# Scores for the row maxima: one product of 512 columns for two heads, with the second layer's selections all on VectorE and a new placing of the last stage's work

### What does this kernel compute?

```python
def _L0_attn_ref(x, Wq, Wk, Wv):             # first layer: one key and value head for all 16 query heads
    dist = jnp.einsum('bhqd,bkd->bhqk', q, k) * scale
    dist = jax.nn.softmax(dist, axis=-1)
    att = jnp.einsum('bhqk,bkd->bhqd', dist, v)
...
def _attn(x, Wq, bq, Wk, bk, Wv, bv, Wo, bo):   # second layer: causal, the 32 largest scores of each row
    scores = jnp.where(causal, neg_inf, scores)
    vals, idx = jax.lax.top_k(scores, K_S)      # K_S = 32
    masked = jnp.put_along_axis(jnp.full_like(scores, -jnp.inf), idx, vals, axis=-1, inplace=False)
    attn = jax.nn.softmax(masked, axis=-1)
    out = jnp.einsum('bhqk,bhkd->bhqd', attn, v)
...
# _L0_ffn_ref: a shared expert of 512 and 15 routed ones of 256, exact gelu, gates of the 3 largest
# _L1_ffn_ref: 8 experts of 512, the 2 largest of each token, silu(gate) * up, then down
x = x + s * g        # after each layer: s the attention, g = silu(FFN)
```

### What was edited?

`scores0` made a head's scores by two products of 256 columns, one for each half of the queries, into the two halves of a bank. Now a bank holds the scores of one half of the queries against the keys of two heads: one product of 512 columns, whose moving operand is two of the four key tiles, side by side. `max0` writes its two maxima for two heads and one half, where they were for one head and two halves. The number of banks and maxima is the same. `POOL_SELECTS` is empty, so VectorE makes the selections of the 14 frames in X too. In G the second FFN is spread over 28 frames instead of 26, and the next frame's scores are issued at slot 4 of 8 instead of 3. Three smaller placings: the first F of chunk 1 has 14 tiles without a search instead of 13, one projection goes from tile 18 to 16, and `ATT1_AT` from 0.1 to 0.15.

```diff
-F0_TILES = 13
+F0_TILES = 14
...
-FFN_FROM, FFN_FRAMES = 6, 26
-
-
-SCORES_AT = dict(F=0.6, X=0.75, G=0.45)
+FFN_FROM, FFN_FRAMES = 6, 28
+
+
+SCORES_AT = dict(F=0.6, X=0.75, G=0.6)
...
-ATT1_AT, Y1_AT = (2, 0.1), (3, 0.0)
+ATT1_AT, Y1_AT = (2, 0.15), (3, 0.0)
...
-Q0_TILE, K0_TILE, V0_TILE = (18, 20, 22, 25), 27, 31
+Q0_TILE, K0_TILE, V0_TILE = (16, 20, 22, 25), 27, 31
...
-POOL_SELECTS = "X"
+POOL_SELECTS = ""
...
                 def scores0(c, u):
                     for h in (2 * u, 2 * u + 1):
+
                         o = score_bank(c, "M", h)
-                        g, s, j = head0(h)
-                        for q in range(2):
-                            t = s * SEQ + q * P
-                            last = nc.tensor.matmul(o[:, q * SEQ:(q + 1) * SEQ], q0[:, j, t:t + P],
-                                                    kg[g][:, s * SEQ:(s + 1) * SEQ], start=True, stop=True)
-                        last.then_inc(scored0, 1)
+                        j, groups = pair_heads(u)
+                        s = u // COLS0
+                        t = s * SEQ + h % 2 * P
+                        keys = gate[:, groups[0]:groups[0] + 2, s * SEQ:(s + 1) * SEQ].bitcast(F32R)
+                        nc.tensor.matmul(o.rearrange("p (g k) -> p g k", k=SEQ), q0[:, j, t:t + P], keys,
+                                         start=True, stop=True).then_inc(scored0, 1)
...
-                        g = 2 * (u % 2) + h % 2
-                        nc.vector.reduce_max(mx0[:, u // 2 % 2, :, 32 * g + R_MAX],
-                                             ps[:, slot_at["M", h] % 3, :].rearrange("p (q k) -> p q k", k=SEQ), AX_X
+                        pair = mx0[:, u // 2 % 2, h % 2, :].rearrange("p (g r) -> p g r", g=NG)[:, 2 * (u % 2):2 * (u % 2) + 2, R_MAX]
+                        nc.vector.reduce_max(pair, ps[:, slot_at["M", h] % 3, :].rearrange("p (g k) -> p g k", k=SEQ), AX_X
                                              ).then_inc(row_max, 1)
```

### What does the profiler show before the change?

One profiled execution on the slowest core, in us unless ns is written; L12 is line 12 of the kernel. 1 busy time (PEld: TensorE's weight loads), 2 busy tenths in 40 slices (PEclk: granted clock), 3 DMA queues, 4 the chain that ended last, 5 costly groups with the idle time before them and its releaser, 6 DMA issues.

```text
span 1959.3 us, 36210 instructions
## 1 busy us (share of the span) xinstructions
PE 1604.6 (82%) x11358; PEld 1081.1 (55%) x11358; DVE 1457.0 (74%) x6699; ACT 1336.5 (68%) x2552; POOL 914.1 (47%) x851
## 2 busy tenths in 40 slices
PE   4699988988898898898898889866999899996333
PEld 4455556655556556556555555644666566664222
DVE  5224878987977888987886888789687766778574
ACT  2356877876876886885786787645787778885443
POOL 2351743642562472382364256222565556553673
PEclk9899999999998999998999999956999999996555
DMA  4231121121130220121112112001122222210111
GB/s 159 56 128 34 53 94 29 51 101 23 40 118 6 49 94 34 45 87 49 34 50 97 23 45 113 5 9 52 60 89 69 76 76 74 78 50 21 40 46 31
DMA packets 42912, 116.92 MB, mean 60 GB/s; under 512 B 7425, under 2 KB 16402, under 8 KB 41938
## 3 DMA queue, kind: packets, MB, share of 16 engines
q1 hardware_dynamic: 27312, 74.87, 11.9%
q0 software_dynamic: 12928, 38.55, 6.2%
q10 hardware_dynamic: 2482, 1.19, 0.2%
HBM read 102.00 MB, written 46.66 MB: 76 GB/s over the span
## 4 chain that ended last, share of the span: by engine, by line
PE 36%; DVE 19%; issue 14%; POOL 14%; ACT 12%; DMA 0%; DVEq 0%; ACTq 0%; POOLq 0%
PE ps L821 6%; DVE xr L1348 6%; POOL hb L1615 5%; DVE top L1341 5%; PE ps L809 5%; DVE mx L1316 4%; ACT e L1133 3%; PE ps L893 3%; PE ps L931 3%; PE ps L833 3%; PE ps L881 2%; POOL w L1702 2%; POOL slots_x L1690 2%; ACT L1133 2%; PE ps L917 2%
## 5 line engine op out<-in xcount | busy, mean ns | idle before, releaser
L1615 POOL TENSOR_TENSOR hb<-hb,gate 128x512 f32<-128x512 f32 x240 | 309.1, 1298 | 235.1 <-ACT hb L1095 234.1
L1348 DVE MATCH_REPLACE8 xr<-top,xr 128x96 f32<-128x96 f32 (+6 forms) x1344 | 402.8, 307 | 0.0
L1341 DVE MAX8 top<-xr 128x8 f32<-128x96 f32 (+6 forms) x1344 | 356.1, 311 | 8.2 <-DVE att L1393 7.0
L809 PE MATMUL ps<-hb,w 128*128 128x512 f32 x544 | 278.5, 601 | 0.0
L1316 DVE TENSOR_REDUCE mx<-ps 128x2 f32<-128x512 f32 x256 | 163.6, 687 | 149.5 <-PE ps L881 145.2
L1739 POOL TENSOR_TENSOR q<-full,high 128x256 fp32r<-128x256 f32 x64 | 47.4, 740 | 444.6 <-ACT high L1188 440.9
L1095 ACT ACTIVATE hb<-ps,b 128x512 f32<-128x512 f32 x272 | 181.9, 683 | 58.7 <-PE ps L802 57.4
L1355 DVE SCALAR_TENSOR_TENSOR e<-xr,e 128x448 f32<-128x448 f32 (+1 forms) x164 | 134.8, 822 | 105.3 <-ACT e L1133 102.5
L800 PE MATMUL ps<-xhi,w1hi 128*128 128x512 f32 x272 | 175.3, 644 | 15.6 <-ACT hb L1095 8.2
L1133 ACT ACTIVATE e<-ps,nm 128x32 f32<-128x32 f32 (+7 forms) x512 | 149.6, 388 | 22.9 <-DVE xr L1348 21.9
L902 PE MATMUL ps<-ident,e 128*128 128x128 f32 x768 | 134.0, 304 | 29.8 <-DVE e L1355 21.8
(11 more groups left out here) (245 smaller groups left out, 3913.1 us busy)
## 6 DMA issues: line engine op xcount, KB each, us to landing
gate<-gates_t SPq DMA_DIRECT2D x120, 256.0 KB, 3.2
raw<-in_w_dram SPq DMA_DIRECT2D x1, 2176.0 KB, 13.8
w<-in_w_dram SPq DMA_DIRECT2D x1, 2176.0 KB, 18.0
xall<-in_x_dram SPq DMA_DIRECT2D x4, 512.0 KB, 7.0
out_dram<-xall SPq DMA_DIRECT2D x8, 256.0 KB, 2.3
slots_x<-g,idx POOLq DMA_INDIRECT x64
w<-slots_y,slots POOLq DMA_INDIRECT x64, 2.6
wq<-in_wq_dram ACTq DMA_DIRECT2D x2, 256.0 KB
```

The lines of the kernel that those rows point to most:

```text
L809: nc.tensor.matmul(ACC, w2[:, t, :], hb[:, t % HB, :], start=(t == 0), stop=False).then_inc(down_done, 1)
L1341: nc.vector.max(top, src).then_inc(top_found, 1)
L1348: nc.vector.match_replace(rest, top, src, TAKEN).then_inc(top_taken, 1)
L1615: nc.gpsimd.tensor_tensor(h, h, gate[:, e % 4, :], ALU.mult).then_inc(gated, 1)
```

### What were the times without the change?

| | before |
|---|---|
| time, median of 3 runs | 1955.5 us (1947.17 to 1958.32) |
| profiled execution: its time, span | 1961.06 us, 1959.3 us |
| mean granted TensorE clock | 0.899 |
| TensorE products busy | 1604.6 us, 82% |
| TensorE weight loads | 1081.1 us, 55% |
| VectorE | 1457.0 us, 74% |
| ScalarE | 1336.5 us, 68% |
| GpSimd | 914.1 us, 47% |
| chain that ended last | PE 36%, DVE 19%, issue 14%, POOL 14%, ACT 12% |

### Faster or slower?

The kernel needs nearly the same time, 0.29% more.

The changed kernel took 1959.06 us, median of 20 runs (1954.16 to 1962.65); the kernel before took 1954.07 us, median of 20 runs. The ratio is 1.0029, 95% interval 1.0018 to 1.0040: some 6 us slower, where 21 us faster was forecast. The two profiled executions took 1961.06 us (before) and 1960.68 us (changed), so the trace of before is 7 us above its median, and differences of a few us between two traces have to be read with care.

What follows compares the result with a forecast made beforehand. It took TensorE and VectorE to share the path in X, TensorE to bound G's FFN part, and nothing to be full at G's end; -10 + 8 - 3 - 17 + 1 = -21 us, to about 1934 us, range 1908 to 1957.

Steps and rivals of the forecast that it cites:

- The spread over 28 frames: Stage G: two frames leave the end, saving about 30 us, and add some 12 us under TensorE's limit: minus 17 us.
- The later scores: Stage G: later scores, taken together with the first frame with 14 tiles, as plus 1 us.
- The products of 512 columns: Scores: 0.08 us saved for each of 256 banks, 20 us of TensorE, half counted: minus 10 us.
- The selections on VectorE: Mostly stage X: 28 selections add 23 us to VectorE, counted plus 8 us; numerators ready sooner, minus 3 us.
- The strongest other side named in the forecast: X passes on all 23 us of selections; G's end stays bound by GpSimd's gathers: 1966 us; slower given 0.09.
- The small placings: First frame with 14 tiles, taken together with the later scores, as plus 1 us.

### Why the prediction of 21 us faster was wrong

The changed kernel is 0.29% slower (0.18 to 0.40), about 6 us, because of the two placings in the last stage taken together. The second FFN over 28 frames instead of 26 measured 0.9997 of the time before when changed alone, the next frame's scores at slot 4 instead of 3 measured 1.0003 alone, and the two together 1.0070 (1.0045 to 1.0095), 9 to 19 us. In the whole change, putting the scores back at slot 3 moved the ratio from 1.0029 to 0.9986, 8 us.

That the loss hangs on the order of TensorE's work was shown by changing the order alone: with both placings, but the scores issued ahead of the FFN step of their slot, the ratio was 1.0006 (0.9989 to 1.0024) instead of 1.0070. Over the 28 frames with FFN the pair cost no idle time on TensorE but clock: against the spread alone it was idle for 50.7 us instead of 50.4 and busy for 399.6 us instead of 389.3 with the same products, at a granted clock of 0.93 instead of 0.96. With the order changed it was busy for 395.4 us at 0.95.

One place in the traces shows how such a loss comes about. Once a frame ScalarE switches its table to the exponential and back: 1.28 us, 1.65 us for six exponentials, 1.28 us, and only then comes the activation that empties a bank for the next FFN product. TensorE stands at that product. With the scores at slot 3 they fill part of the wait and 0.93 us are left of it; at slot 4, behind the FFN product, TensorE idles 2.32 us. Over the 5 us that followed the granted clock was 0.66, with a part of the time at 1.2 GHz, and four products took 3.49 us instead of 1.96. Why the clock falls at one place and not at another was not shown: with the spread alone a wait of 2.14 us was followed by four products in 1.96 us, and with the order changed a wait of 1.37 us at the place above was followed by four in 3.65 us.

The Trainium skill describes a clock oscillation in which the wait between groups of products is followed by a group at half clock, so that both are paid ("TensorE: Matmul & The Clock Gate", "HAM oscillation — how this bites in real kernels"). The place above agrees: 1.4 us more idle (2.32 against 0.93) were followed by 1.5 us more for the next four products (3.49 against 1.96). The wait of 2.14 us that four products in 1.96 us followed shows no such second price.

The steps of the forecast:

- **The spread over 28 frames, minus 17 us: wrong, and the largest term.** It had two frames free at the end worth 30 us, and 12 us of TensorE work for them beside the FFN. Measured, the two frames that went had taken 22.5 us, and two more with FFN cost 20.4 us (419.3 for 26, 439.7 for 28). A free frame was put at 15 us, from a range of 12 to 19; the seven frames further back do take 17 us each (119.5 in all), but the two that went, just behind the FFN, took 11. And TensorE at 91% busy was taken as the limit, so that only its work would count; it was busy only 9.2 us more in the 20.4 us. The other 11.2 us it waited, and its waits for ScalarE before the scores and before the FFN's products grew by 10.7 us (20.7 to 31.4).
- **The later scores, taken with the longer first frame as plus 1 us: the term that turned the sign.** Alone the scores measured 1.0003, 0.6 us, and the term was right. What was missed is that a slot on TensorE is an order against the FFN step of the same slot, and that the spread moves these steps. Which work fills a wait for ScalarE depends on both values, and the pair measured 9 to 19 us.
- **The products of 512 columns, minus 10 us: the mechanism was wrong.** The forecast took 0.31 us for a bank of two products against 0.23 us for one. Both traces have 0.74 us for two banks, and 0.58 and 0.57 us from the first of these products to the next other one; the first stage X, which has no search beside it, takes 39.1 us instead of 39.0. The 0.31 us came from one merged row, set against the distance of two starts in another stage. Over the whole kernel with this part alone the score products were busy for 114.4 us instead of 117.6, 3.2 us less and not 20. An estimate from the Trainium skill's rule for the isolated gap of a product at full clock, columns divided by 2.4 GHz plus 2.5 ns ("TensorE: Matmul & The Clock Gate", "Back-to-back issue gap"), is about 218 ns for two of 256 and 216 ns for one of 512; the trace agrees that the two ways take the same time. Alone this part still measured 0.9977 (0.9965 to 0.9988), 4.5 us; where that comes from stays open.
- **The selections on VectorE, plus 5 us net: wrong in sign.** Alone they measured 0.9978 (0.9968 to 0.9988), 4.3 us faster. VectorE's selections took 14.2 us more, not 23, and the stages X of the first attention did not get longer: 380.7 us, and 380.2 to 384.2 in the five kernels with an unchanged first layer. The strongest other side named in the forecast, that VectorE passes on the whole cost, did not come about either.
- **The small placings (one more first tile without a search, a projection two tiles earlier, an attention share at 0.15), in the plus 1 us: mis-sized.** Alone they measured 0.9968 (0.9951 to 0.9985), 6 us faster.

What stays open: the parts do not add up. Multiplied, the product, the selections, the small placings and the pair give 0.9993, and the whole is 1.0029; without the later scores they give 0.992, and 0.9986 was measured. A part of it lies in the first layer. From the first score product of its first attention to the first search of the last stage, the five kernels with an unchanged first layer took 1125.7 to 1127.2 us, 1126.5 in the mean. Against that the selections alone took 4.1 us less, the small placings alone 7.6 less and the product alone 3.2 more, 8.5 less in sum; the whole change took 5.4 less. These are single executions. That the parts shorten the same waits would fit, but pairs of them were not tried.

### What carries over to other kernels?

In a hand-placed schedule, a slot number is an order on each engine: before moving one, look at what the engine will then stand in front of, and keep the independent work ahead of the product that waits for a slow partner. Price a stage that is to be stretched by its own time per frame, and one that is to be cut by the frames that really go, not by the busy time of the fullest engine. Placings that interact have to be measured together: two that were neutral alone cost 0.7% (0.45 to 0.95) as a pair.

### What did the hardware show unexpectedly?

- Short waits on TensorE were followed by a lower clock at some places and not at others. Behind a wait of 2.32 us the next four products of 128 by 512 took 3.49 us instead of 1.96, with a granted clock of 0.66 over the 5 us that followed; behind 1.37 us in another order of the work four took 3.65 us; behind 0.93 us and behind 2.14 us, in a kernel whose seven frames ran at 1.00, four took 1.96 us each time.
- Two products of 256 columns and one of 512, all read as fp32r, took TensorE the same time: 0.74 us for two banks either way, with half the weight loads.
- A switch of ScalarE's table cost 1.28 us and nothing beside it: the load began at 1415.40, the first exponential started at 1416.69 us.
